# Language-model tower on one core: an own prologue on free PSUM banks, expert activations and embedding work in other half-steps

## What was changed

The prologue gets its own functions `lead`: it gathers six chunks into six row buffers at once, in place of two, transposes into PSUM banks that the steps use later, and splits a chunk's four full blocks in one operation each. GpSimd's constants stand in another order around the gathers, and the decoder's weight loads wait for the last gather. In the steps the embedding's pieces stand in other half-steps: the first 256 columns are split in half-steps 2 and 3, the tail in 3 and 5, the rest in 6 and 7, with one block of 128 columns at a time on DVE; the 15 products stand in half-steps 6 and 7 (8 and 7) in place of 5 to 7 (5 each). DVE's loop over pairs starts one half-step later. In the decoder the second expert activation `relu2(.., 1)` of step 7 comes behind the tanh in place of ahead of it, and `y1` of step 0 ahead of the hidden state, with `pr` behind it.

```diff
-        rows = sb("rows", [P, 2, GK])
+        rows = sb("rows", [P, LEAD, GK])
...
+        lead_t = (pA, z_f[0])
+        lead_t4 = (z_igo[0][0], z_igo[1][0])
+        lead_x = z_igo[1][1]
+        lead_row = (2, 3, 4, 5, 0, 1)
...
+            sp.wait_ge(s_rows[lead_row[LEAD - 1]], 16)
             sp.dma_start(raw[:, UD, :], ud).then_inc(s_dec, 16)
...
+            def gather(k):
+                chunk = k // 2 if k % 2 == 0 else NCH - 1 - k // 2
+                nc.gpsimd.indirect_dma_start(rows[:, lead_row[k], :], None, table,
+                                             bass.IndirectOffsetOnAxis(ap=idx[:, chunk:chunk + 1], axis=0)).then_inc(s_rows[lead_row[k]], 16)
+            pool.wait_ge(s_idx, 3)
+            gather(0)
+            gather(1)
+            nc.gpsimd.memset(halfneg[:], -0.5).then_inc(s_const, 1)
+            gather(2)
+            gather(3)
             nc.gpsimd.tensor_copy(ident16[:], ident[:]).then_inc(s_const, 1)
             nc.gpsimd.memset(xT[:, 0:P], 0.0).then_inc(s_const, 1)
             nc.gpsimd.memset(xT[:, (NCH + 1) * P:], 0.0).then_inc(s_const, 1)
             nc.gpsimd.memset(ones[:], 1.0).then_inc(s_const, 1)
+            gather(4)
+            gather(5)
...
             for j in range(-LEAD, 0):
-                embed(j, j // 2, j % 2, True, j >= -4)
+                embed(j, j // 2, j % 2, j >= -2, j >= -4)
...
                 if t:
+                    if h == 2:
+                        act.wait_ge(e_t01, c + SEED)
+                        act.wait_ge(e_conv, c + SEED * 5)
+                        nc.scalar.activation(rT_hi[:, q, 0:2 * P], pA[:, 0:2 * P], ACT.Copy, scale=SX).then_inc(e_hi, SEED // 2)
                     if h == 3:
                         act.wait_ge(e_t4, c + SEED * 7)
-                        if not isinstance(c, int) or c > -SEED * (LEAD - 1):
-                            act.wait_ge(e_conv, c + SEED * 5)
                         nc.scalar.activation(rT_hi[0:D, q, 4 * P:5 * P], pB[0:D, 0:P], ACT.Copy, scale=SX).then_inc(e_hi4, SEED)
-                    if h == 5:
+                    if h == 6:
                         act.wait_ge(e_tr, c + SEED * 7)
-                        nc.scalar.activation(rT_hi[:, q, 0:2 * P], pA[:, 0:2 * P], ACT.Copy, scale=SX).then_inc(e_hi, SEED // 2)
-                    if h == 6:
-                        act.wait_ge(e_lo, c + SEED * 6 + SEED // 2)
                         nc.scalar.activation(rT_hi[:, q, 2 * P:4 * P], pA[:, 2 * P:4 * P], ACT.Copy, scale=SX).then_inc(e_hi, SEED // 2)
...
+            def lead(j):
+                q = j % 2
+                act.wait_ge(e_t4, SEED * (j + 7))
+                if j > 1 - LEAD:
+                    act.wait_ge(e_conv, SEED * (j + 5))
+                nc.scalar.activation(rT_hi[0:D, q, 4 * P:5 * P], lead_t4[q][0:D, 0:P], ACT.Copy, scale=SX).then_inc(e_hi4, SEED)
+                act.wait_ge(e_tr, SEED * (j + 7))
+                nc.scalar.activation(rT_hi[:, q, 0:4 * P], lead_t[q][:], ACT.Copy, scale=SX).then_inc(e_hi, SEED)
+                if j == -LEAD:
                     act.wait_ge(s_row, 1)
                     act.wait_ge(s_clear, 1)
                     for k in range(3):
                         nc.scalar.activation(bpart[0:PARTS, k * 4 * P:(k + 1) * 4 * P], b_rows[k][0:PARTS, :], ACT.Copy).then_inc(s_bpart, 1)
-                    for k in (UF, UB, WF, WB):
-                        nc.scalar.activation(hi[:, k, :], raw[:, k, :], ACT.Copy, scale=S / HS if k in (UF, UB) else S).then_inc(s_whi, 1)
+                if 1 - LEAD <= j <= 4 - LEAD:
+                    k = (UF, UB, WF, WB)[j + LEAD - 1]
+                    act.wait_ge(s_lstm, 16 * 6)
+                    nc.scalar.activation(hi[:, k, :], raw[:, k, :], ACT.Copy, scale=S / HS if k in (UF, UB) else S).then_inc(s_whi, 1)
+                if j >= -3:
+                    lead_high(j - 1)
+                if j >= -4:
+                    col = ((NCH - 3) * D - j // 2 * D) if q else j // 2 * D + 2 * D
+                    act.wait_ge(e_hx, SEED * (j + 5))
+                    nc.scalar.activation(h1[:].rearrange("p c d -> p (c d)")[:, col:col + D], hx[:], ACT.Copy).then_inc(e_h1, SEED)
+                if j >= -3:
+                    col = j // 2 * P + 3 * P if q else (NCH - 1) * P - j // 2 * P
+                    act.wait_ge(e_xnT, SEED * (j + 4))
+                    nc.scalar.activation(xT[:, col:col + P], lead_x[:, 0:P // 2].bitcast(F16), ACT.Copy).then_inc(e_xT, SEED)
+            for j in range(-LEAD, 0):
+                lead(j)
+            lead_high(-1)
...
                     if first and s == 7:
                         relu2(i - 1, 0)
-                        relu2(i - 1, 1)
...
                         if s == 7:
+                            relu2(i - 1, 1)
                             relu2(i - 1, 2)
...
-                if t and h < 5:
+                if t and h in (0, 1, 2, 4, 5):
                     if h == 0:
-                        pe.wait_ge(s_rows[q], i * 16 + 64)
-                        if later or j > -LEAD:
-                            pe.wait_ge(e_split, SEED * (j + 6))
+                        pe.wait_ge(s_rows[q], i * 16 + 32)
+                        pe.wait_ge(e_split, SEED * (j + 6))
+                    if h == 4:
+                        pe.wait_ge(e_lo, SEED * (j + 1))
                     if h == 2:
                         nc.tensor.transpose(pB[0:D, 0:P], rows[:, q, (NK - 1) * P:GK], ident[:]).then_inc(e_t4, SEED)
                     else:
-                        m = h if h < 2 else h - 1
+                        m = h if h < 2 else h - 2
                         tr = nc.tensor.transpose(pA[:, m * P:(m + 1) * P], rows[:, q, m * P:(m + 1) * P], ident[:])
-                        if h == 4:
+                        if h == 1:
+                            tr.then_inc(e_t01, SEED)
+                        if h == 5:
                             tr.then_inc(e_tr, SEED)
-                if c and h >= 5:
-                    if h == 5:
+                if c and h >= 6:
+                    if h == 6:
                         pe.wait_ge(e_split, SEED * (j + 6))
                         if t:
                             pe.wait_ge(e_r4, SEED * (j + 7))
                         if x:
                             pe.wait_ge(e_xT, SEED * (j + 4))
-                    for m, k in PRODUCTS[(h - 5) * 5:(h - 4) * 5]:
+                    for m, k in PRODUCTS[(h - 6) * 8:(h - 5) * 8]:
...
+            def products(q, last_, dst):
+                for m, k in PRODUCTS:
+                    rows_k = D if m == NK - 1 else P
+                    last = mm(dst, (rT_hi[:, q, :], rT_hi[:, q, :], rT_lo[:, q, :])[k][0:rows_k, m * P:(m + 1) * P],
+                              (cw_hi, cw_lo, cw_hi)[k][0:rows_k, m, :], start=(m, k) == (0, 0))
+                last.then_inc(last_, SEED)
+            def lead(j):
+                q = j % 2
+                buf = lead_row[j + LEAD]
+                pe.wait_ge(s_rows[buf], 16)
+                if j >= 2 - LEAD:
+                    pe.wait_ge(e_split, SEED * (j + 5))
+                nc.tensor.transpose(lead_t4[q][0:D, 0:P], rows[:, buf, (NK - 1) * P:GK], ident[:]).then_inc(e_t4, SEED)
+                for m in range(NK - 1):
+                    tr = nc.tensor.transpose(lead_t[q][:, m * P:(m + 1) * P], rows[:, buf, m * P:(m + 1) * P], ident[:])
+                tr.then_inc(e_tr, SEED)
+                if j >= 1 - LEAD:
+                    pe.wait_ge(e_split, SEED * (j + 6))
+                    if j >= -4:
+                        pe.wait_ge(e_hx, SEED * (j + 5))
+                    products(1 - q, e_conv, pB[:, 2 * P:2 * P + D])
+                if j >= -3:
+                    pe.wait_ge(e_xn, SEED * (j + 4))
+                    if j > -3:
+                        pe.wait_ge(e_xT, SEED * (j + 3))
+                    nc.tensor.transpose(lead_x[:, 0:P // 2].bitcast(F16), xn[:], ident16[:]).then_inc(e_xnT, SEED)
...
+                if h == 2 and t:
+                    dve.wait_ge(e_hi, c + SEED + SEED // 2)
+                    low_rows(q, slice(0, P), pA[:, 0:P], P, e_lo0, SEED)
                 if h == 3:
                     if n:
                         if not steps:
                             dve.wait_ge(e_mv, c)
                         v.tensor_scalar(ve[:], mv[:, 1:2], EPS, None, ALU.add).then_inc(e_ve, SEED)
                     if t:
-                        dve.wait_ge(e_hi4, c + 2 * SEED)
-                        low_rows(q, slice(4 * P, 5 * P), pB[0:D, 0:P], D, e_r4, SEED)
+                        low_rows(q, slice(P, 2 * P), pA[:, P:2 * P], P, e_lo, SEED)
...
                 if t:
                     if h == 5:
-                        dve.wait_ge(e_hi, c + SEED + SEED // 2)
-                        low_rows(q, slice(0, P), pA[:, 0:P], P, e_lo, SEED // 2)
+                        dve.wait_ge(e_hi4, c + 2 * SEED)
+                        if x:
+                            dve.wait_ge(e_xT, c - SEED)
```

(122 more changed lines are left out.)

## The program it belongs to

```python
gathered = emb[clip(x[..., None] + arange(-4, 5), 0, 50256)]       # 16 x 512 x 9 x 64
h = einsum('btkh,ohk->bto', gathered, W) + b
xn = layernorm(h)
h_fwd = lstm(xn @ Wf + bf, Uf);  h_bwd = lstm(xn @ Wb + bb, Ub, reverse=True)   # last states only
dec = lstm(repeat(concat(h_fwd, h_bwd)) @ Wd + bd, Ud, return_sequences=True)
h = h + dec @ Wo + bo
f = layernorm(h)
top_w, top_i = top_k(softmax(relu(f @ r_w1 + r_b1) @ r_w2 + r_b2), 2)
h1 = relu(f @ e_w1[e] + e_b1[e]); h2 = relu(h1 @ e_w2[e] + e_b2[e]); y[e] = h2 @ e_w3[e] + e_b3[e]
out = h + sum over the two chosen e of softmax(top_w)[e] * y[e]
```

## The kernel as it stood

| what | value |
|---|---|
| time, median of 3 runs | 1823.07 us (1823.03 to 1824.31) |
| profiled execution, time | 1825.34 us |
| profiled execution, span | 1823.5 us |
| busy PE, PEld, DVE, ACT, POOL | 85%, 71%, 79%, 61%, 14% of the span |
| chain that ended last | DVE 36%, issue 32%, PE 14%, ACT 9%, POOL 8% |
| PE clock granted, first slice, second and later slices | 0.7, 0.5 |
| stretch 200 to 420 us (embedding in the steps): PE, DVE, ACT busy | 219.64, 200.99, 172.77 us of 220 |
| stretch 440 to 830 us (mostly steps alone): PE, DVE, ACT busy | 311.00, 322.04, 275.31 us of 390 |
| stretch 1000 to 1300 us (decoder): PE, DVE, ACT, POOL busy | 255.75, 223.33, 148.42, 48.79 us of 300 |

### Profiler output for the unedited kernel

The page is one execution under the profiler, slowest core; times in us unless marked ns, Lnnn a source line. Parts: engine busy times, 40 slices in busy tenths (PEclk is TensorE's granted clock), DMA queues, the critical chain, the costliest instruction groups (busy, mean ns, idle before and its releaser), DMA issues.

```text
span 1823.5 us, 78427 instructions
## 1 busy us (share of the span) xinstructions
PE 1555.4 (85%) x25216; PEld 1297.9 (71%) x25216; DVE 1446.0 (79%) x9964; ACT 1111.0 (61%) x8726; POOL 256.2 (14%) x341
## 2 busy tenths in 40 slices
PE   5999999999877777777768888888888888888887
PEld 4888888888666666666656777777777777777775
DVE  5999999999788888888876777777777777777776
ACT  4777777777677777777754444444545444445443
POOL 3222222222000000000001111111111111111111
PEclk7555555555555555555555555555555555555555
DMA  3111111111000000000000000000000000000000
GB/s 112 40 39 40 45 39 39 41 44 33 3 1 0 0 0 0 0 0 0 0 1 3 2 3 2 2 3 2 2 3 2 3 2 2 3 2 3 2 2 4
DMA packets 17737, 23.81 MB, mean 13 GB/s; under 512 B 12709, under 2 KB 12710, under 8 KB 17702
## 3 DMA queue, kind: packets, MB, share of 16 engines
q0 software_dynamic: 5120, 18.88, 3.7%
q1 hardware_dynamic: 12582, 4.50, 1.0%
HBM read 21.27 MB, written 2.10 MB: 13 GB/s over the span
## 4 chain that ended last, share of the span: by engine, by line
DVE 36%; issue 32%; PE 14%; ACT 9%; POOL 8%; DVEq 1%; DMA 0%; POOLq 0%; ACTq 0%
PE z_igo_f L521 7%; DVE csf L883 6%; POOL ex L349 6%; DVE csb L883 5%; DVE gfcf L875 5%; DVE hhif L888 4%; DVE rT_lo L816 4%; PE z_f_f L521 3%; ACT gff L365 3%; DVE gfcb L875 3%; DVE h32b L890 3%; ACT tcf L380 2%; PE z_igo_b L521 2%; POOL rstd L347 2%; DVE h32f L890 1%
## 5 line engine op out<-in xcount | busy, mean ns | idle before, releaser
L521 PEld LDWEIGHTS z_igo_f<-hhif,hi 128*128 128x128 f16 x3072 | 222.8, 105 | 315.9 <-DVE hhif L888 301.0
L521 PE MATMUL z_igo_f<-hhif,hi 128*128 128x16 f16 x3072 | 311.5, 182 | 144.1 <-DVE hhif L888 136.1
L365 ACT ACTIVATE gff<-z_f_f 128x16 f32<-128x16 f32 x1024 | 186.3, 182 | 373.1 <-PE z_f_f L521 369.3
L521 PE MATMUL z_igo_f<-hhif,lo 128*128 128x16 f16 x3072 | 288.4, 175 | 0.0
L521 PE MATMUL z_igo_f<-hlof,hi 128*128 128x16 f16 x3072 | 233.9, 175 | 0.0
L521 PEld LDWEIGHTS z_igo_f<-hhif,lo 128*128 128x128 f16 x3072 | 231.2, 109 | 0.0
L888 DVE SCALAR_TENSOR_TENSOR hhif<-gof,tcf 128x16 f16<-128x16 f32 x1024 | 176.9, 173 | 57.6 <-ACT tcf L380 25.9
L875 DVE TENSOR_TENSOR gfcf<-gff,z_f_b 128x16 f32<-128x16 f32 x512 | 87.5, 171 | 144.4 <-ACT gff L365 136.2
L895 DVE TENSOR_TENSOR hlof<-h32f,hhif 128x16 f16<-128x16 f32 x1024 | 179.4, 175 | 26.2
L376 ACT ACTIVATE gof<-z_igo_f 128x16 f32<-128x16 f32 x1024 | 196.6, 192 | 0.0
L521 PE MATMUL z_f_f<-hlof,hi 128*128 128x16 f16 x1024 | 195.9, 191 | 0.0
(11 more groups left out here) (210 smaller groups left out, 6201.0 us busy)
## 6 DMA issues: line engine op xcount, KB each, us to landing
out_h<-yout SPq DMA_DIRECT2D x64, 32.0 KB
rows<-in_table,idx_c POOLq DMA_INDIRECT x62, 3.6
raw<-in_L_attn_Wd SPq DMA_DIRECT2D x2, 256.0 KB, 5.4
raw<-in_L_attn_Uf SPq DMA_DIRECT2D x1, 256.0 KB, 2.9
raw<-in_L_attn_Ub SPq DMA_DIRECT2D x1, 256.0 KB, 4.2
raw<-in_L_attn_Wf SPq DMA_DIRECT2D x2, 128.0 KB, 5.4
raw<-in_L_attn_Wb SPq DMA_DIRECT2D x2, 128.0 KB, 5.5
raw<-in_L_attn_Ud SPq DMA_DIRECT2D x1, 256.0 KB, 5.4
```

What stands on the lines that cost most here:

```text
L365: a.activation(gf[d][:], z_f[d][:, k * B:(k + 1) * B], ACT.Sigmoid, scale=1 / S).then_inc(af_, 1)
L521: return nc.tensor.matmul(o, l, r, start=start, stop=True, skip_group_check=True)
```

## Expected

The prediction took the kernel as a recurrence bound by each step's round trip through PE, ACT and DVE, not engine throughput. Prologue 5, embedding steps 4 and decoder 1 us sum to 10 us off, so 1813 us, range 1805 to 1821.

## Measured

The kernel needs nearly the same time, 0.18% less.

The changed kernel took 1820.03 us (median, 1819.41 to 1821.09), the kernel before 1823.39 us (1823.02 to 1824.32) beside it: a ratio of 0.9982 with a 95% interval of 0.9974 to 0.9989, so about 3.4 us faster. The profiled executions have spans of 1818.7 and 1823.5 us.

The account below looks back on a forecast made before the run.

Parts of the forecast that it names:

- the seam: Encoder steps with embedding, between pairs: moving DVE's loop edge behind half-step 1 returns 0.2 us from each of 29 pairs, 6 us.
- the prologue: Before the first recurrent product: own banks and six gathers at once let chunks overlap; about 5 us come off.
- the decoder: Step 7: moving the activation behind the tanh frees ACT, but the hidden state still waits for the sum over ex; 1 us.
- the steps with embedding: Encoder, 29 pairs: 6 us back from DVE's moved loop edge, 2 us given back for grouped products; 4 us gained.
- give 2 us back for products in groups of 8 and 7: Encoder steps with embedding: larger groups leave PE less room before the next recurrent product, costing 2 us.
- the strongest way to the other side: Long product groups hold up both recurrences 0.3 us in each of 58 half pairs, 17 us; near 1828 us; slower: 0.09.
- The estimate of 17 to 20 us: Prologue, six chunks paced by DVE: 3 us per normalised chunk, 2 us for the other two, against 23.7 us before.

## Afterwards

### Why the prediction was right about the seam and wrong in its other terms

The forecast was 1813 us, 10 us off, in a range of 1805 to 1821; 3.4 us came off. That the time is inside the range is luck: the prologue and the decoder gave more than forecast, and the steps with embedding, forecast to gain 4 us, lost 8.2 us.

The main cause is the regrouping of the embedding's 15 products on PE, from 5, 5 and 5 to 8 and 7 in the last two half-steps of each group of eight. The step of the forecast that failed is "give 2 us back for products in groups of 8 and 7". The mechanism, less room ahead of the next recurrent product, was named rightly, the size was not. With five products left out in each group of eight half-steps, the fourth and eighth steps of a pair fell from 2.050 and 2.007 us to 1.78 us, and the 29 pairs from 429.9 to 416.0 us: a cost of 14 us, not 2. With all 15 products kept and the embedding's places put back (5, 5 and 5) the 29 pairs took 417.1 us, so it is not the number of products as such. The case named as the strongest way to the other side, 0.3 us in each of 58 half pairs, was nearly what happened (0.24 us in each). It had been taken for a tail and not worked out from the spacing of the products.

Two things overrun the room, and the forecast had nothing for the second. Products start 0.053 us apart, so three more take 0.16 us, and in the kernel before the last of five had started only 0.12 us ahead of the next recurrent product (64.59 and 64.71 us in the timeline of PE), 0.07 us more than one such step. And the group of eight starts 0.16 us late, a median of 0.22 us behind the product ahead of it in place of 0.053 us, because it waits for the split of the tail on DVE, which the change moved from half-step 3 to half-step 5. By these rows the overrun is an estimated 0.16 + 0.16 - 0.07 = 0.25 us. The two traces show the same: by the median the recurrent product behind the eight starts 0.31 us after the end of the hidden state that it reads, in place of 0.06 us, and the one behind the seven 0.47 us after it, in place of 0.22 us, so each direction is held up by 0.25 us in a half pair. With five products left out the late start stayed and cost some 2 us, in the third and seventh steps. Groups of 8 and 7 that start on time were not run, so how the 14 us divide between size and late start is open. The changed kernel leaves the fourth of the eight half-steps without any embedding work on PE, beside two that overrun.

PE did not let the ready recurrent product pass: its input was ready at 63.79 us, and it started at 64.12 us, 0.05 us behind the start of the last of the eight. The Trainium skill's page "TensorE: Matmul & The Clock Gate", in Part 3, section "The mechanism", says that matmuls start and end in program order. The trace agrees.

The seam, a longer first step of a pair laid to the edge of DVE's loop, was right. The first step of a pair went from 2.006 to 1.784 us, and with DVE's loop edge alone put back it was 2.006 us again and the 29 pairs took 5.7 us more; 6 us was forecast. The edge stands behind half-step 1 now, where DVE in the kernel before sat idle for 0.17 us ahead of the hidden state (the idle time noted at 46.31 us in its timeline).

The prologue gave 9.0 us in place of 5. The estimate of 17 to 20 us from first transpose to first step was right (17.3 us), but it was set against the wrong time. The forecast took the row at 11.75 us for the first transposes and counted 23.7 us for six chunks; those are the transposes of the second chunk. The first start at 7.87 us, so the six chunks took 27.6 us, and the change took off 10.3 us. Of these 1.3 us went back, since the first transposes now start at 9.18 us: the first gather lands at 9.04 us in place of 7.73 us. Why it lands later was not tried.

The decoder failed by a misread row: 7.1 us came off in place of 1. The forecast had the hidden state wait for the end of the sum over ex, 0.16 us long, so that an earlier tanh would change nothing. In the kernel before the tanh and the sum ended within 0.02 us of each other, so its rows could not tell which of the two held the hidden state. In the kernel after DVE starts the hidden state 0.08 us into that sum, in all 63 chunks; what had held it was the tanh behind two expert activations. With the second activation alone put back ahead of the tanh the step took 1.794 us again and the decoder 862.0 us, against 854.3 us.

A term was missing. The encoder's pairs without embedding, which the diff does not touch, took 3.0 us longer, 0.12 us at each back edge of DVE's loop. Ten or five clears put into DVE's program ahead of that loop, its body unchanged, took the loss away (437.3 and 437.2 us in place of 440.8 us, and 437.8 us in the kernel before).

Put together: 9.0 and 7.1 us off from prologue and decoder, 8.2 us back in the embedding pairs (14 us in the fourth and eighth steps, some 2 us in the third and seventh steps and 0.5 us in the first pair, less 8 us from the first and fifth steps), 3.0 us for the loop's place and 0.7 us in the next three pairs. With the embedding's places put back, all else as changed, the kernel took 1808.17 us, against 1825.68 us for the kernel before beside it.

### What to carry to other kernels

Filler work on an engine that also runs a recurrence has to fit the gap between two recurrent operations, slot by slot: take the pitch of the filler from the trace, times its count, add the time by which its inputs come late, and compare the sum with the gap. Whatever overruns is paid in every period; here each of two interleaved recurrences paid 0.25 us in each half pair. Before a row of a chain is taken for the first of its kind, look for earlier ones in the timeline: the chain shows only what ended last. When two things hold up the same operation, read when the next operation starts after each of them, not when they end. And when a change adds or removes instructions ahead of a loop, time the untouched loops as well.

### What the runs showed that was not expected

The back edge of one and the same DVE loop took 0.191 or 0.287 us from the branch to the next instruction, by where the loop stood in the program: 0.287 us in the changed kernel, 0.191 us with five and with ten instructions more ahead of it and in the kernel before.

The Trainium skill's page "Runtime: NRT & Kernel Launch", section "Instruction fetch mechanics", says that a taken branch breaks the sequential prefetch of instructions, and that a target outside the part held has to be fetched first. The trace agrees that the instruction behind a taken branch comes late; no run here shows whether a fetch makes the difference between the two values.
